# Pad copies of the expert stage issued behind the row loads of tiles 12 to 14 instead of ahead of them

**Profile.** One profiled execution on the slowest core, in us unless ns is written; L12 is line 12 of the kernel. 1 busy time (PEld: TensorE's weight loads), 2 busy tenths in 40 slices (PEclk: granted clock), 3 DMA queues, 4 the chain that ended last, 5 costly groups with the idle time before them and its releaser, 6 DMA issues.

```text
span 329.0 us, 8922 instructions
## 1 busy us (share of the span) xinstructions
PE 304.5 (93%) x2917; PEld 277.6 (84%) x2917; DVE 249.2 (76%) x852; ACT 189.5 (58%) x401; POOL 161.1 (49%) x221
## 2 busy tenths in 40 slices
PE   7999999988897799999999989998889999999992
PEld 4888988978796799998987767776879999999992
DVE  3777888878895489689765899878986668766844
ACT  3246876654463366465476656654667776677343
POOL 0022677867877776984885754212022143414210
PEclk9999999999999999999999999999999999999997
DMA  7993011121126536223402200000000000000001
GB/s 216 414 407 104 16 35 34 34 58 51 47 76 181 176 90 194 58 75 89 131 27 69 84 4 2 2 3 3 2 0 2 17 3 16 16 16 0 17 19 36
DMA packets 17051, 23.22 MB, mean 71 GB/s; under 512 B 3440, under 2 KB 14448, under 8 KB 16224
## 3 DMA queue, kind: packets, MB, share of 16 engines
q1 hardware_dynamic: 14016, 17.84, 16.6%
q0 software_dynamic: 2272, 4.69, 4.2%
q10 hardware_dynamic: 720, 0.14, 0.2%
HBM read 16.93 MB, written 6.73 MB: 72 GB/s over the span
## 4 chain that ended last, share of the span: by engine, by line
PE 52%; DVE 15%; issue 5%; POOL 3%; DMA 2%; ACT 2%; SPq 0%; DVEq 0%; POOLq 0%
PE ps L2104 9%; PE ps L2105 9%; PE ps L1931 5%; PE ps L2168 3%; PE ps L1695 3%; PE ps L1697 3%; PE ps L1696 3%; PE ps L1917 2%; PE ps L2026 2%; PE ps L2035 2%; DMA routed<-sb_rows_of,sb_row 2%; PE ps L2048 2%; PE ps L2065 2%; DVE sb_work L1504 2%; POOL routed L493 1%
## 5 line engine op out<-in xcount | busy, mean ns | idle before, releaser
L2104 PE MATMUL ps<-sb_w_hi,sb_fh_hi 128*128 128x256 f32 x256 | 61.0, 283 | 1.3 <-DVE sb_w_lo L957 0.6
L2105 PE MATMUL ps<-sb_w_lo,sb_fh_hi 128*128 128x256 f32 x256 | 59.8, 278 | 0.0
L2104 PEld LDWEIGHTS ps<-sb_w_hi,sb_fh_hi 128*128 128x128 f32 x256 | 48.2, 188 | 2.3 <-issue 1.1
L2105 PEld LDWEIGHTS ps<-sb_w_lo,sb_fh_hi 128*128 128x128 f32 x256 | 48.2, 188 | 0.0
L493 POOL DMA_INDIRECT routed<-sb_rows_of,sb_row x32 | 32.0, 999 | 11.8 <-issue 8.7
L643 POOL TENSOR_TENSOR sb_w_lo<-sb_x_in,sb_w_hi 128x256 fp32r<-128x256 f32 x24 | 17.5, 757 | 34.9 <-DVE sb_w_hi L1627 34.9
L1931 PE MATMUL ps<-sb_w,sb_stage 128*128 x234 | 32.7, 276 | 0.0
L477 POOL TENSOR_TENSOR sb_veps_h<-sb_mv_h,sb_eps 128x2 f32<-128x2 f32 x16 | 5.0, 312 | 50.7 <-DVE sb_mv_h L970 45.3
L595 POOL DMA_INDIRECT answers<-sb_stage x24 | 24.1, 1005 | 10.7 <-ACT sb_stage L777 5.1
L1931 PEld LDWEIGHTS ps<-sb_w,sb_stage 128*128 128x128 f32 x234 | 29.2, 192 | 0.1
L1695 PE MATMUL ps<-sb_w_hi,sb_rT_hi 128*128 x78 | 28.5, 365 | 0.2 <-ACT sb_stage L771 0.2
(11 more groups left out here) (307 smaller groups left out, 922.6 us busy)
## 6 DMA issues: line engine op xcount, KB each, us to landing
sb_stage<-in_w SPq DMA_DIRECT2D x2, 1408.0 KB, 13.6
sb_stage<-routed SPq DMA_DIRECT2D x24, 65.0 KB, 1.8
sb_w<-in_w SPq DMA_DIRECT2D x1, 1536.0 KB, 18.6
sb_x_in<-in_x_tok SPq DMA_DIRECT2D x1, 1024.0 KB, 8.7
sb_x_in<-in_ff_h SPq DMA_DIRECT2D x1, 1024.0 KB, 5.9
sb_xT_in<-in_ff_h SPq DMA_DIRECT2D x1, 1024.0 KB, 5.3
sb_got_first<-answers SPq DMA_DIRECT2D x4, 256.0 KB, 3.3
sb_w<-answers SPq DMA_DIRECT2D x4, 256.0 KB, 3.9
```

The lines of the kernel that those rows point to most:

```text
L2104: mm(dst, w_hi, x_hi, start=start, stop=False)
L2105: last = mm(dst, w_hi, x_lo, start=False, stop=stop and exact)
```

**Old kernel.**

- median of 3 runs (lowest to highest): 332.93 us (330.13 to 336.45)
- the profiled execution: its time, its span: 330.89 us, 329.0 us
- TensorE busy over the span: 304.5 us, 93%
- VectorE, ScalarE, GpSimd busy: 76%, 58%, 49%
- granted TensorE clock, mean of the span: 0.994
- load of the first half of `ff_h` by SyncE, issue to landing: 5.9 us
- load of one tile's rows, issue to landing (39 of them): 1.8 us least, 3.1 us most
- load of the second half of `ff_h` (L433), issued at 124.71 us, to landing: 5.3 us

**Task.**

```
scores = softmax(x2d @ gate_w.T); top_scores, sel = top_k(scores, 2)
sel_flat = sel.reshape(-1); counts = bincount(sel_flat, length=8)
order = argsort(sel_flat, stable=True)
token_idx = order // 2
routed_in = x2d[token_idx] * top_scores.reshape(-1)[order][:, None]
for e in range(8):                      # rows of expert e only
    h = silu(xe @ w1[e]) * (xe @ w3[e]) # 128 -> 352
    out = out + h @ w2[e]               # 352 -> 128
out = zeros.at[token_idx].add(routed_out)
```

**Modification.** The pad copies are issued behind the loads of tiles 12 to 14 rather than between tiles 11 and 12. `AHEAD` is 15 and `FLY` is 3, so the condition names tile 12 instead of tile 9. Number, size and contents of all DMAs stay.

```
                 for t in range(PHASE_FIRST[phase], PHASE_FIRST[phase + 1], FLY):
                     load_rows(t, FLY)
-                    if t == AHEAD - 2 * FLY:
+                    if t == AHEAD - FLY:
                         sp.wait_ge(tb["ends"], 1)
                         pads(0, EXPERTS)
             sp.wait_ge(wt["moe_lo"], EXPERTS)
             sp.dma_start(ff_out[:, :, :], A["ff_out"]).then_inc(ld["ff"], 16)
             sp.wait_ge(g0["res"], BATCHES)
             sp.dma_start(ff_h[0], A["ff_h"][:, 0:FF_TILES, :]).then_inc(ld["ff_h0"], 16)
```

**Effect.** Change in run time: +0.83%.

The changed kernel takes 335.52 us (median of 36 runs, 332.73 to 338.87) against 331.99 us of the kernel before over as many runs (329.80 to 338.17). The ratio is 1.0083, with a 95% interval of 1.0061 to 1.0105: slower by 0.8%, which is 2.8 us (2.0 to 3.5). The profiled execution took 334.95 us with a span of 333.1 us; before it was 330.89 and 329.0.

A forecast was written before the change was run, and what follows sets the result against it. TensorE was taken to bound this stretch except at two gaps, before tiles 12 and 15. The terms -2.3 us, +2.3 us and -0.5 to +0.7 us gave no change: 333.0 us, range 330.6 to 335.4.

The forecast's parts named there:

- The wait at tile 12 closes: TensorE before tile 12's transpose: with the pads moved, loads of tiles 12 to 14 go out earlier, closing the 2.32 us gap.
- It is given back at tile 15: TensorE before tile 15's transpose: it arrives 2.3 us sooner and waits about 4 us for that tile's rows, +2.3 us.
- Tile 15's load cannot start sooner: SyncE before tile 15's row load: the last pad lands by about 109, so the load starts at about 110 us.
- the last scatter would land sooner: Last scatter before tile 15's row load: without the overlapping 1,024 KB ff_h load it may land near 107 us, against 109.56.
- The rows land in 1.8 to 3.1 us: Tile 15's row load, sharing DMA engines with ff_h: landing at 112 to 113.1 us against 112.46; -0.5 to +0.7 us on top.
- the way to end slower: Tile 15's rows queue wholly behind ff_h, landing about 113.7 us, 1.2 us late; delayed pads add another; about 335 us.
- Waits may be added and moved as time: TensorE's waits at tiles 12 and 15, summed as plain time: -2.3 us at the first, +2.3 us at the second.
- Within 2%: Whole kernel: time within 2% of the kernel before, chance 0.95; faster by over 2% 0.02, slower by over 2% 0.03.

**Why the forecast of no change was near and the kernel is 0.8% slower.**

The main cause: the pads (eight small copies by SyncE), taken out of the place where they made a 2.3 us wait at tile 12, now push the 1,024 KB weight load `ff_h` from 103.79 to 108.28 us, to 2.65 us ahead of the load of tile 15's rows instead of 6.70, while that load itself must wait for the last pad to land. The rows take 4.21 us to land instead of 1.97. Tile 15 starts 2.0 us later for it, counted from tile 11 (14.66 us against 12.69), and TensorE's two waits of 2.3 and 1.7 us become one of 6.1 us, in which the granted clock falls from 1.00 to 0.50, which costs another 1.5 us (tile 15 to 17 in 5.71 us instead of 4.21). Together that is 3.5 us in one execution of each kernel, as much as the difference of the medians and the upper end of the 2.0 to 3.5 us by the ratio of 1.0083.

**The wait at tile 12 closes (predicted -2.3 us).** Right: tile 11 to 12 went from 4.55 to 2.06 us.

**It is given back at tile 15, since that tile's rows end the path (predicted +2.3 us).** Right. TensorE came to tile 15 earlier and waited there; the wait of 6.13 us is about 4 us, as forecast, and the 2 us by which tile 15 came late on top.

**Tile 15's load cannot start sooner, because the last pad must land first (predicted about 110 us, against 110.49 before).** Right: it went out at 110.93 us, in an execution that ran 0.7 us late as a whole. That the last scatter would land sooner without `ff_h` beside it was right too: with only the `ff_h` load moved behind the scatters, the scatter's 6.06 us became 2.90, the row load went out at 108.21 us, and the kernel took the same time as before (ratio 0.9993, 0.9949 to 1.0037). In the changed kernel that advance is lost to the pads, which landed at 109.99 us.

**The rows land in 1.8 to 3.1 us (predicted -0.5 to +0.7 us in all).** Wrong: they took 4.21 us, and in all it came to +2.0 us. This term was sized by the range of the row loads before the change. The trace holds a landing for 13 of those 39, and hardly any ran behind so many bytes; of the two that took 3.1 us, one was issued at 127.51 us, 2.8 us behind the second half of `ff_h`, and landed 0.6 us after it. The term to take was the landing of the first half itself, which was named only as the way to end slower: it was issued at 108.28 us and took 6.5, so it landed at about 114.8, and the rows landed at 115.14, just behind. With half of those bytes ahead the rows took 2.57 us. With `ff_h` ahead of the pads the rows took 1.82 us, but then the last pad was issued 2.5 us later and landed at 112.86, and the ratio was 1.0138 (1.0073 to 1.0203). So it is the sequence of pads, weights and rows together that sets tile 15, not one neighbour. The landing of the weights is not the whole of it: with the same order of loads and TensorE's wait filled with transposes, the rows landed 1.9 us behind them, and why is open. By the Trainium skill, page "DMA: Bandwidth & Descriptors", section "Queues, rings and completion order", each DMA engine takes the descriptors of one queue in order; the trace agrees, with rows that land 0.4 us behind the `ff_h` issued 2.65 us ahead of them.

**Waits may be added and moved as time (the sum -2.3 + 2.3).** This step failed unseen: it took a us of waiting to cost a us wherever it lies. Two waits of 2.3 and 1.7 us left the clock at 1.00. One of 4.4 us, in the kernel with half of `ff_h` behind the rows, took it to 0.50 and lost 2.4 us with tile 15 only 0.2 us late; its ratio was 1.0108 (1.0053 to 1.0163), no better than the changed kernel's, as the clock came back at about the same time (118.9 us against 118.5) and the earlier tile did more of its work at 0.50. The same kernel with that wait filled by products (matmuls whose results nothing reads) kept 1.00 and came back to 1.0020 (0.9988 to 1.0052). Filled by transposes it also kept 1.00 and came to 1.0051 (1.0020 to 1.0082), with tile 15's rows 0.8 us later that time. That shows the clock to be a loss of its own; with the late rows it is the whole loss as far as these intervals can tell. The Trainium skill, page "TensorE: Matmul & The Clock Gate", section "Part 1: The HAM clock gate (the "warmup" mystery)", says that the throttled state is the default and activity releases it, between 1.2 and 2.4 GHz only; the trace agrees, with 0.50 and 1.00 granted.

The forecast of 333.0 us and its range, 330.6 to 335.4, thus had the landing too short and the clock at nothing: the measured median of 335.52 us lies 0.1 us above the range. The range stood around a median of 332.93 us of three runs; as a change it allowed 2.5 us more, and 3.5 came by the medians, 2.8 by the ratio. The way to end slower, rows that queue wholly behind `ff_h` for about 335 us, is the half of the cause that was seen; that it came so near the measured time is in part luck, as it had 1.2 us for the rows and another for late pads, where 2.0 us for the rows and 1.5 for the clock were measured. Within 2% was right.

What stays open: the filling was not tried long enough to cover the changed kernel's whole wait, nor were the weights loaded behind all rows with the pads in their new place. With 4.5 us of its wait filled and 2.6 us left empty the clock still fell, after TensorE had resumed.

**What to carry to other kernels.**

Before work is moved out of a wait, look at which transfer sets the next wait and what will then stand ahead of it in the same queue: a load issued 1.2 to 3.1 us behind 1 MB landed after that 1 MB here, whatever such loads took elsewhere. A wait that is closed early and given back later joins the later one, and one long wait can cost more than two short ones with the same sum, because TensorE's clock fell in it; so look at the granted clock behind the joined wait. Of the three places tried for the small pads, they cost least where they were, far from the tile that needed them, although they made a wait of 2.3 us there.

**What the runs showed of the hardware.**

- The clock did not fall in waits of 2.3 and 1.7 us that lay 8 us apart, and fell in one of 4.4 us. With 2.6 us idle behind 4.5 us of back-to-back transposes it also fell, but only about 4 us after those ended, with TensorE at work again for over 1 us; with 1.0 us idle behind 4.3 us of them it did not.
- Products whose results nothing reads kept the clock at 1.00 with nothing of a wait left empty, and transposes with 1.0 us left empty.
- When tile 15's rows came earlier the clock did not come back earlier: it was back at 1.00 at about 118.5 us with tile 15 started at 115.19, and at about 118.9 with tile 15 started at 113.72.
- The last scatter was seen landed 6.06 us after its start beside a 1,024 KB load, and 2.90 us after it without.
- A row load issued 1.2 us behind `ff_h` (1,024 KB) took 4.48 us, one issued 2.65 us behind it took 4.21, and one issued 3.1 us behind it took 4.61. In these three and in two kernels with 512 KB ahead the rows landed 0.3 to 1.9 us after the weights.
